# GpSimd in place of VectorE for the differences of groups two to four, with new instruction orders

**Trace summary.** The page is one execution under the profiler, slowest core; times in us unless marked ns, Lnnn a source line. Parts: engine busy times, 40 slices in busy tenths (PEclk is TensorE's granted clock), DMA queues, the critical chain, the costliest instruction groups (busy, mean ns, idle before and its releaser), DMA issues.

```text
span 189.2 us, 2901 instructions
## 1 busy us (share of the span) xinstructions
PE 174.3 (92%) x957; PEld 138.6 (73%) x957; DVE 139.0 (73%) x367; ACT 124.5 (66%) x207; POOL 74.5 (39%) x69
## 2 busy tenths in 40 slices
PE   7899998987999999999999999899899999899940
PEld 7557763864988889897799898687688875476930
DVE  0699998999999989989999658538722583624671
ACT  3894787769149878327776651578976578876820
POOL 1022303762253438226043076442539332289520
PEclk9999999999999999999999999999999999999997
DMA  4869520100001000000000000000001000000202
GB/s 115 257 164 417 246 75 10 50 8 3 0 3 53 5 0 0 0 3 0 0 0 2 3 2 0 0 3 0 0 2 55 3 0 0 2 0 22 68 25 59
DMA packets 6705, 7.83 MB, mean 41 GB/s; under 512 B 545, under 2 KB 5665, under 8 KB 6433
## 3 DMA queue, kind: packets, MB, share of 16 engines
q1 hardware_dynamic: 6688, 7.63, 12.3%
HBM read 6.58 MB, written 1.05 MB: 40 GB/s over the span
## 4 chain that ended last, share of the span: by engine, by line
PE 69%; DVE 13%; issue 9%; ACT 4%; POOL 2%; POOLq 0%; DVEq 0%; ACTq 0%
PE c_bank L1430 35%; PE y_bank L1335 10%; PE b_bank L1364 6%; DVE state L882 4%; PE b_bank L1359 2%; PE rep_bank L1322 2%; PE sum_bank L1430 2%; PE b_bank L1430 2%; PE b_bank L1391 2%; PE c_bank L1266 2%; DVE read L892 1%; PE b_bank L1406 1%; PE b_bank L1399 1%; PE y_bank L1342 1%; POOL read L340 1%
## 5 line engine op out<-in xcount | busy, mean ns | idle before, releaser
L882 DVE TENSOR_TENSOR_SCAN state<-rep_bank,keep 128x256 f32<-128x256 f32 x62 | 38.5, 672 | 0.3 <-PE rep_bank L1322 0.2
L1335 PEld LDWEIGHTS y_bank<-attend_pack,read 128*128 128x128 f32 x256 | 31.6, 191 | 4.1 <-issue 1.6
L1335 PE MATMUL y_bank<-attend_pack,read 128*128 128x128 f32 x256 | 32.8, 277 | 0.4
L347 POOL TENSOR_TENSOR rstd<-varied,power 128x4 f32<-128x4 f32 x15 | 15.2, 1012 | 22.9 <-DVE varied L941 21.5
L356 POOL TENSOR_TENSOR hid_odd_low<-hid,hid_odd_high 128x512 fp32r<-128x512 f32 x12 | 15.5, 1301 | 17.7 <-ACT hid L595 17.7
L595 ACT ACTIVATE hid<-c_bank,scales_pack 128x512 f32<-128x512 f32 x31 | 21.1, 684 | 0.0
L1430 PE MATMUL c_bank<-hid_even_high,hidden_rounded 128*128 128x512 f32 x64 | 19.6, 417 | 0.5 <-ACT gate L578 0.5
L589 ACT ACTIVATE hid_odd_high<-c_bank,scales_pack 128x512 fp32r<-128x512 f32 x16 | 11.0, 690 | 13.7 <-PE c_bank L1430 13.7
L589 ACT ACTIVATE hid_even_high<-c_bank,scales_pack 128x512 fp32r<-128x512 f32 x15 | 10.3, 688 | 13.7 <-PE c_bank L1430 13.5
L1430 PE MATMUL c_bank<-hid_odd_low,hidden_rounded 128*128 128x512 f32 (+1 forms) x64 | 18.4, 393 | 0.8 <-DVE hid_odd_low L1037 0.5
L1430 PE MATMUL c_bank<-hid_even_low,hidden_rounded 128*128 128x512 f32 x64 | 18.4, 397 | 0.0
(11 more groups left out here) (195 smaller groups left out, 364.1 us busy)
## 6 DMA issues: line engine op xcount, KB each, us to landing
hidden_pack<-hidden SPq DMA_DIRECT2D x2, 1024.0 KB, 10.3
xt<-x_tok SPq DMA_DIRECT2D x4, 256.0 KB, 2.9
xT_lent<-x_chan SPq DMA_DIRECT2D x3, 256.0 KB, 5.0
mlp_pack<-mlp SPq DMA_DIRECT2D x1, 768.0 KB, 7.3
out<-xT_lent SPq DMA_DIRECT2D x3, 256.0 KB, 2.3
attend_pack<-attend SPq DMA_DIRECT2D x1, 640.0 KB, 4.8
metric_pack<-metric SPq DMA_DIRECT2D x1, 448.0 KB, 5.9
xT_lent<-x_chan SPq DMA_DIRECT2D x2, 128.0 KB, 2.6
```

Of the source, the lines that this page charges most:

```text
L347: nc.gpsimd.tensor_tensor(rstd[n][:], varied[n][:], power[:], ALU.pow).then_inc(ln_rstd[n], 1)
L882: ins = nc.vector.tensor_tensor_scan(state[:, e % STATES, at], rep_bank[e % 2][:, at], keep[:, a * T + s * SEQ:a * T + (s + 1) * SEQ], 0.0 ...
L1335: ins = nc.tensor.matmul(y1_bank[:, tile(j)], read[:, e % READS, tile(j)], out_w_rep_sb[:, e, :], start=(e == 0 and j == 0), stop=False, s ...
```

**Starting point.**

| | before |
|---|---|
| median of three executions | 190.48 us |
| the profiled execution's own time | 191.1 us |
| its span in the profile | 189.2 us |
| TensorE busy | 174.3 us (92%) |
| VectorE busy | 139.0 us (73%) |
| ScalarE busy | 124.5 us (66%) |
| GpSimd busy | 74.5 us (39%) |

**Computes.**

```python
def scan_attention(x):                      # 16 heads of 8 channels
    v, q = split(x @ vq_w.T)
    k = sigmoid(x @ key_w.T + key_b)
    kv[t] = k[t] * kv[t-1] + (1 - k[t]) * v[t]      # 8 x 8 per head, along the tokens
    return (q . kv) @ out_w.T + out_b

def routed(x):                              # one of 8 matrices, picked by logits and noise
    idx = argmax(log_softmax(logits) - log(-log(u)))
    return x @ W[idx] + b[idx]

def metric_attention(x):                    # linear attention through a symmetric metric
    p = x @ projection;  return ((p @ M) @ p.T @ p) @ mixer_w.T + mixer_b

def mlp(x):                                 # 128 -> 512 -> 512 -> 512 -> 128
    h = silu(x @ w1.T * s1) * (x @ w2.T * s2)
    h = gelu(h @ h1.T * g1);  h = gelu(h @ h2.T * g2)
    return h @ w3.T * s3

x = norm(x + scan_attention(x));    x = norm(x + routed(x))
x = norm(x + metric_attention(x));  x = norm(x + mlp(x))
```

**Change tried.**

`value_steps` for groups 1 to 3 becomes a GpSimd instruction of the same shape, in GpSimd's list; group 0 has its own calls (`first_steps`), which stay on VectorE. The lists of GpSimd, ScalarE, VectorE and TensorE are put in a new order; apart from the three moved calls each list holds the same calls as before. The diff, cut to the definition and to the parts of the lists that belong to the first third of the execution (there are others like them further on):

```diff
--- before.py
+++ after.py
@@ -340,6 +340,14 @@
                 nc.gpsimd.tensor_tensor(read[:, e % READS, :], state[:, e % STATES, :], query[:, a * T:(a + 1) * T],
                                         ALU.mult).then_inc(read_ready_pool, 1)
 
+            def value_steps(a):
+                pool.wait_ge(proj_out, PROJECTIONS * a + 2)
+                pool.wait_ge(dv_high, 2 * a)
+                pool.wait_ge(dv_ready, 2 * a)
+                seqs = slice(a * GS, (a + 1) * GS)
+                nc.gpsimd.tensor_tensor(dvalue[:].rearrange("p (s t) -> p s t", s=GS), value[:, seqs, 0:SEQ],
+                                        value[:, seqs, 1:SEQ + 1], ALU.subtract).then_inc(dv_whole, 1)
+
             def inverse_std(n, g):
                 pool.wait_ge(ln_varied[n], g + 1)
                 if n == 3 and 0 < g <= POOL_OUTS:
@@ -378,62 +386,65 @@
             constants()
             attend_residual(0)
             read_state(0, 3)
+            value_steps(1)
             read_state(0, 6)
+            value_steps(2)
+            inverse_std(0, 0)
             passed_weights()
-            inverse_std(0, 0)
             read_state(1, 1)
             attend_residual(1)
+            read_state(1, 3)
             inverse_std(1, 0)
-            read_state(1, 3)
             read_state(1, 5)
             read_state(1, 7)
+            value_steps(3)
             inverse_std(2, 0)
-            attend_residual(2)
+            inverse_std(0, 1)
             read_state(2, 2)
-            inverse_std(0, 1)
...
@@ -616,8 +627,8 @@
                 nc.scalar.activation(narrowed, c_bank[0][:], ACT.Copy, scale=s3_sb[:, 0:1]).then_inc(narrow_done, 1)
 
             sigmoid_table()
+            first_value(0)
             cast_rows(0)
-            first_value(0)
...
@@ -1040,9 +1051,9 @@
 
             first_steps(0)
             top_logit()
+            shifted_logits()
             first_steps(1)
             first_low(0)
-            shifted_logits()
             first_low(1)
             first_scan(0)
             first_scan(1)
@@ -1053,42 +1064,40 @@
             read_state(0, 2)
             low_values(0, 1)
             scan(0, 3)
-            route_on(0)
             scan(0, 4)
+            read_state(0, 4)
             scan(0, 5)
-            route_on(1)
-            read_state(0, 4)
-            route_on(2)
             scan(0, 6)
             read_state(0, 5)
             scan(0, 7)
+            route_on(0)
+            read_state(0, 7)
+            route_on(1)
+            direct_product(0)
+            route_on(2)
+            low_values(1, 0)
             route_on(3)
-            value_steps(1)
             route_on(4)
-            read_state(0, 7)
+            low_values(1, 1)
             route_on(5)
-            direct_product(0)
-            route_on(6)
-            route_on(7)
-            low_values(1, 0)
-            low_values(1, 1)
             norm_sum(0, 0)
             norm_stats(0, 0)
+            route_on(6)
             norm_moments(0, 0)
+            route_on(7)
             norm_varied(0, 0)
             scan(1, 0)
             norm_shift(0, 0)
-            direct_product(1)
+            scan(1, 1)
             read_state(1, 0)
-            value_steps(2)
-            scan(1, 1)
             scan(1, 2)
+            scan(1, 3)
...
@@ -1570,152 +1578,152 @@
                 replicate(0, 2)
                 project(3)
                 project(4)
+                attend(0, 0)
                 replicate(0, 3)
-                attend(0, 0)
                 attend(0, 1)
                 replicate(0, 4)
                 attend(0, 2)
                 replicate(0, 5)
                 project(5)
+                project(6)
+                replicate(0, 6)
+                project(7)
+                replicate(0, 7)
                 attend(0, 3)
-                replicate(0, 6)
-                replicate(0, 7)
-                project_metric()
-                project(6)
-                project(7)
                 attend(0, 4)
                 attend(0, 5)
                 attend(0, 6)
                 attend(0, 7)
                 attend_direct(0)
+                project_metric()
+                project(8)
                 replicate(1, 0)
-                sum_query(1)
-                project(8)
                 project(9)
                 project(10)
+                replicate(1, 1)
+                replicate(1, 2)
                 project(11)
-                replicate(1, 1)
+                replicate(1, 3)
                 transposes(0, 0)
-                replicate(1, 2)
                 routed(0)
...
             def with_weights(form):
                 exact[0] = form
+                replicate(2, 2)
+                attend(1, 6)
                 attend(1, 7)
                 attend_direct(1)
                 replicate(2, 3)
                 transposes(0, 2)
                 attend(2, 0)
-                attend(2, 1)
+                up_of(0, 0)
                 gate_of(0, 0)
                 gate_of(0, 1)
-                up_of(0, 0)
+                up_of(0, 1)
+                attend(2, 1)
                 gate_of(0, 2)
-                up_of(0, 1)
+                replicate(2, 4)
+                up_of(0, 2)
+                transposes(1, 0)
+                up_of(0, 3)
+                gate_of(0, 3)
+                sum_query(3)
+                replicate(2, 5)
...
```

More of the change, by code:

```diff
@@ L419, in _ @@
             low_product(2, 1)
+            inverse_std(3, 0)
             low_gelu(2, 1, 0)
-            inverse_std(3, 0)
+            centre_last(0)
             scale_last(0)
@@ L427, in _ @@
             low_gelu(2, 2, 1)
+            inverse_std(3, 1)
+            centre_last(1)
+            scale_last(1)
             low_product(3, 0)
             low_product(3, 1)
+            inverse_std(3, 2)
             low_gelu(3, 1, 0)
-            centre_last(1)
             low_gelu(3, 1, 1)
-            inverse_std(3, 1)
             low_gelu(3, 1, 2)
-            scale_last(1)
-            inverse_std(3, 2)
             low_gelu(3, 2, 0)
@@ L636, in _ @@
             projected(6)
-            round_weights(0)
-            sum_low_halves(0)
             high_values(1, 0)
             high_values(1, 1)
+            sum_low_halves(0)
+            projected(7)
             sum_low_halves(1)
-            projected(7)
+            round_weights(0)
             projected(8)
             projected(9)
+            copy_proj_metric()
             norm_out(0, 0)
+            move_x1(0)
             projected(10)
-            move_x1(0)
-            copy_proj_metric()
             silu_table(1)
@@ L652, in _ @@
             norm_out(1, 0)
+            move_x2(0)
             high_values(2, 0)
-            move_x2(0)
+            high_values(2, 1)
             move_heads(0)
-            high_values(2, 1)
+            move_mixed(0)
             round_weights(1)
-            move_mixed(0)
             round_weights(2)
+            high_values(3, 0)
+            high_values(3, 1)
             norm_out(2, 0)
@@ L674, in _ @@
             whole_gelu(0, 1, 0)
-            keep_residual(0)
-            norm_out(1, 1)
-            move_x2(1)
             high_gelu(0, 1, 1)
             whole_gelu(0, 1, 1)
+            keep_residual(0)
+            high_gelu(0, 1, 2)
+            norm_out(1, 1)
+            high_gelu(0, 1, 3)
+            move_x2(1)
+            whole_gelu(0, 1, 2)
             move_heads(1)
[L681 to L684, removed]
             whole_gelu(0, 1, 3)
@@ L698, in _ @@
             silu(1, 0)
+            silu(1, 1)
             move_x1(2)
-            silu(1, 1)
+            silu(1, 2)
             high_product(1, 0)
             high_product(1, 1)
-            silu(1, 2)
+            high_product(1, 2)
             silu(1, 3)
-            high_product(1, 2)
             high_product(1, 3)
+            high_gelu(1, 1, 0)
+            whole_gelu(1, 1, 0)
             move_x2(2)
-            high_gelu(1, 1, 0)
+            high_gelu(1, 1, 1)
             move_heads(2)
-            high_gelu(1, 1, 1)
-            whole_gelu(1, 1, 0)
             keep_residual(1)
             move_mixed(2)
+            whole_gelu(1, 1, 1)
             high_gelu(1, 1, 2)
-            whole_gelu(1, 1, 1)
+            high_gelu(1, 1, 3)
             whole_gelu(1, 1, 2)
-            high_gelu(1, 1, 3)
             whole_gelu(1, 1, 3)
@@ L727, in _ @@
             high_gelu(1, 2, 3)
+            move_x1(3)
             whole_gelu(1, 2, 3)
@@ L754, in _ @@
             whole_gelu(2, 2, 1)
+            keep_residual(2)
             high_gelu(2, 2, 2)
@@ L789, in _ @@
             narrow_out_last(0)
+            keep_residual(3)
             narrow_out_last(1)
@@ L1099, in _ @@
             mask_gram(0)
+            top_remainder()
             scan(2, 0)
-            top_remainder()
+            direct_product(2)
+            residual_of_metric(0)
             read_state(1, 6)
-            residual_of_metric(0)
             low_values(2, 1)
```

(140 more changed lines are left out.)

74 lines of the change are left out of this document (29 added, 45 removed).

**Forecast.** VectorE was taken to bound the early part and TensorE the later; 1.2 us from two differences plus 0.8 us from the power made at most 2.0 us, cut to 1.3 us: 190.48 - 1.3 = 189.2 us, between 187.6 and 190.7 us.

**After the run.** The kernel now needs 0.9% less time.

| | before | after |
|---|---|---|
| median of 17 runs each, in turns on one chip | 190.29 us | 189.60 us |
| lowest to highest | 189.72 to 191.15 us | 187.15 to 191.53 us |
| mean of the 17 | 190.33 us | 189.06 us |
| the profiled execution's own time / its span | 191.1 / 189.2 us | 191.53 / 189.8 us |

The ratio is 0.991, with a 95% interval of 0.989 to 0.994: faster by 1.6 us. It compares the runs within 1.5% of each kernel's fastest and so leaves out the three longest of after; over all 17 the means differ by 1.27 us. The times of after fall into two groups: six from 187.15 to 187.94 us, then none until 189.14 us, and eleven up to 191.53 us. The six average 187.58 us, the eleven 189.86 us. No run of the kernel before is under 189.6 us.

What follows compares the result with a forecast made beforehand.

Steps and rivals of the forecast that it cites:

- The end moves only by how much earlier the MLP of group 0 can begin: After VectorE's early stretch TensorE is always busy (58 to 80 us), so only an earlier start of group 0's MLP shortens the kernel.
- the 2.0 us of the sum: Most the MLP's start could gain: 1.2 us from two differences taken off VectorE plus 0.8 us from its wait for the power.
- The discount of a third: About two thirds of 2.0 us kept, 1.3 us, since part of the freed time turns into waits for replicated values and evictions.
- Two of three differences count, 0.61 us each: Two differences leaving VectorE's bound stretch free 1.2 us; the third, made while TensorE is full, counts for nothing.
- The power first gives up to 0.8 us: GpSimd raises the first variance to its power before waiting for the routed weights, ending VectorE's 0.79 us idle wait.
- GpSimd's room: GpSimd can take the differences at 1.28 to 1.64 us each, as it idles 3.09 us ahead of the product at 20.32 us.
- The rival: Routed weights come 5 us later, not 3; the first routed product waits, giving about 191.2 us; 0.16 for slower.

**Why the prediction was nearly right, and by which wrong steps.**

The forecast was 189.2 us, 1.3 us less than before. Measured were 189.60 us against 190.29 us as medians of 17 runs, 189.06 against 190.33 us as means, and a ratio of 0.991 (0.989 to 0.994). The direction holds; the size holds by luck, since two misses cancel.

**The main cause has two halves.** The first is the move of the differences to GpSimd: the compute up to the last norm is about 0.5 to 0.9 us shorter. With the end of the kernel undisturbed (twelve useless products at the end of TensorE's list, of which more below) the times are 188.51 us for the kernel before and 187.98 us for the change, and the traces, counted from GpSimd's first product, have 168.21 and 167.48 us (0.87 us between the means of three traces each). With the three differences put back on VectorE in the new orders the kernel took 189.95 us, so the gain rests on the move; whether it needs all of the new orders stays open, as the old orders with the move and an earlier power took 188.66 us (beside a kernel before of 190.67 us, not 190.14 us), in a trace as short as that of the whole change.

The second half is at the very end: a 16 KB packet of instructions goes through the DMA engines while the last 128 KB of output are stored. Where it starts ahead of the store's end, SyncE waits 2.9 to 3.4 us for the store; where it starts behind, 1.4 to 1.5 us. All traces of the old orders with their own end have the long wait. After the change one trace has the long wait (191.53 us) and one, with two more warm-up products, the short one (187.86 us), and 6 of 17 runs are about 2.3 us shorter than the rest. The other eleven average 189.86 us, 0.47 us under the kernel before; the six take the mean down by another 0.80 us, and together that is the 1.27 us between the means. That the packet costs this was shown by putting it off: the twelve useless products took the kernel before from 190.14 to 188.51 us, and drew the times of the changed kernel into one group of 187.87 to 188.24 us. Which timed runs had the packet behind the store is inferred from their times.

The Trainium skill, "Runtime: NRT & Kernel Launch", "Instruction fetch mechanics", says that instructions come in blocks of 16 KiB over the sequencer's own DMA queue and that this cost is mostly hidden. The traces agree on the size, 16,384 bytes a packet. The last packet's cost is not hidden, 1.4 to 2.0 us; what the earlier ones cost was not tried.

**"The end moves only by how much earlier the MLP of group 0 can begin": this step failed.** With the store out of the way it began 2.04 us earlier, just the 2.0 us of the sum, yet the first product of the hidden layer came only 0.73 us earlier. The 1.31 us between went into a new 0.60 us wait of TensorE for VectorE's rounding of the MLP's input, and 0.71 us of other groups' products that the new order puts there. From the hidden layer on both kernels take 118.1 us to TensorE's last useful product. The mark should have been a product behind the last of these waits, not the first of the MLP. Even behind it "only" does not hold: a stretch of TensorE's list at about 160 us takes 3.58 to 3.60 us in all five traces with the differences on GpSimd and 3.93 to 3.95 us in all six with them on VectorE. Why was not traced, and in the change the rest of the list takes as much longer. The discount of a third stood for all this and was too small: 0.5 to 0.9 us were kept of 2.0, not 1.3.

**"Two of three differences count, 0.61 us each": the third was missed.** That was read from where the old order makes it, in a stretch that TensorE fills. The new order needs it early: GpSimd makes it at 48.9 us, ahead of the MLP. Put back on VectorE in the new orders in good time, each of the three delayed VectorE's instructions by 0.58 to 0.62 us, and the kernel took 189.95 instead of 187.98 us (both with the store out of the way). The two that were counted were counted on a row that doesn't hold them: VectorE was read as the limit from 34 to 46 us, and they start at 22.03 and 31.27 us; from 20 to 34 us VectorE works 12.98 and TensorE 13.18 of 14 us. In the old orders the same move brought nothing (190.55 us against 190.50 us): there the second difference waited 5.37 us for ScalarE and then stood in front of the power for which VectorE waits, and the power and the MLP began 0.34 us later.

**"The power first gives up to 0.8 us": mis-sized.** VectorE's 0.79 us wait did go. But done alone, it took the kernel from 188.51 to 188.74 us, and its trace shows 0.22 us. The 0.79 us was one execution's; in two other traces of the old orders the same wait was 0.37 and 0.23 us.

**GpSimd's room: held.** Its differences took 1.04 to 1.49 us (1.28 to 1.64 forecast), and ScalarE, which takes them up, stood still for none of them.

**The rival: its delay came, its harm did not.** The fear was that the routed weights come so late that the first product with them waits. They were taken up 2.5 to 3.0 us later, near the 3 us forecast, and not 5. It was close: in the profiled execution after the change they were ready 0.23 us ahead of the other input of that product, ScalarE's copy.

**The end of the kernel was not in the forecast at all.** It held for the compute alone, whose gain it put about twice too high, and the last store filled the gap.

**What to carry to other kernels.**

Look at what ends the kernel before counting what an earlier compute is worth: when the wait for the last store differs between executions, see whether a packet of instructions lies in it, and compare two versions with it out of the way, too. When an order changes, price a moved instruction at its place in the new order, and measure the gain behind the stretch in which the bounding engine has new waits, and again at the end, not at the first instruction that comes earlier. A move into an engine that takes its list in order is worth nothing where it waits ahead of the instruction that another engine needs.

**What the runs showed of the hardware that was not expected.**

- A 16 KB instruction packet that runs beside the last output store took 1.4 to 1.55 us in five traces, and the store's last packet started 2.1 to 2.25 us after it began; useless work at the end of TensorE's list shortened the kernel by 1.6 us. What sets the moment of that packet, beyond its moving with TensorE's end, was not tried.
- VectorE's difference took 0.66 to 0.69 us in most places, and 1.76 us in the new orders with the differences back on VectorE, where it started at 33.98 us beside a product of GpSimd that ran from 33.55 to 35.18 us; GpSimd's difference took 1.04 us, and 1.49 us where it started 0.12 us into a 0.70 us product of VectorE. The Trainium skill, "SBUF — State Buffer", "Who interferes with whom", has the later of two such instructions wait until the first is through. The traces come near it: VectorE lost 1.1 of the 1.2 us that were left of GpSimd's product, and GpSimd lost 0.45 of the 0.58 us left of VectorE's.
- TensorE's projections at the start took 1.06 us for a pair in one execution and 0.60 us in another, while the profile's clock row shows full clock in both. But the traces hold no clock record before 9.62 us in the first and 5.79 us in the second, and a pair takes 0.60 us only from 5.81 us on in the second, while all pairs of the first lie ahead of its record. That the clock was at its lower level until then would fit; no row shows it. Two more warm-up products did not change the kernel's time for the better (190.50 us against 190.25 us).
